# Tokenizer preparation of a vision tower: inputs turned without a doubled copy, ScalarE's exponentials in another order, two products on GpSimd

**Profiler page.** One profiled execution on the slowest core, in us unless ns is written; L12 is line 12 of the kernel. 1 busy time (PEld: TensorE's weight loads), 2 busy tenths in 40 slices (PEclk: granted clock), 3 DMA queues, 4 the chain that ended last, 5 costly groups with the idle time before them and its releaser, 6 DMA issues. The chain is left out here.

```text
span 1590.7 us, 32698 instructions
## 1 busy us (share of the span) xinstructions
PE 1451.4 (91%) x12350; PEld 938.1 (59%) x12350; DVE 1210.0 (76%) x2359; ACT 952.5 (60%) x2340; POOL 587.9 (37%) x612
## 2 busy tenths in 40 slices
PE   3699499999999999999878888699999799999997
PEld 2388267776766677777656666566665344444443
DVE  8898467777777777777715265369998899999996
ACT  7798378787888888787723143378885233233331
POOL 1000145544455555444500000037777533333332
PEclk9699689999999999999987899899999999999999
DMA  3033522333333332333262064457874344444443
GB/s 97 6 91 97 174 82 98 98 106 111 115 111 99 98 98 98 98 106 105 86 219 82 14 213 146 142 172 219 218 209 127 93 96 103 101 98 107 99 100 86
DMA packets 238093, 183.75 MB, mean 116 GB/s; under 512 B 168560, under 2 KB 169968, under 8 KB 237936
## 3 DMA queue, kind: packets, MB, share of 16 engines
q1 hardware_dynamic: 237936, 181.66, 39.8%
HBM read 94.37 MB, written 59.97 MB: 97 GB/s over the span
## 5 line engine op out<-in xcount | busy, mean ns | idle before, releaser
L1218 PE MATMUL al_ps<-w,al_xT 128*128 128x512 f32 (+2 forms) x1024 | 352.6, 498 | 0.0
L1218 PEld LDWEIGHTS al_ps<-w,al_xT 128*128 128x128 f32 x1024 | 193.1, 194 | 127.5 <-issue 107.3
L2376 POOL TENSOR_TENSOR ff_zq<-ff_z,ff_back 128x1024 bf16<-128x1024 fp8e4 x64 | 122.5, 1915 | 210.9 <-DVE ff_z L2400 210.9
L2342 ACT ACTIVATE ff_sg<-af_ps 128x1024 f32<-128x1024 f32 x64 | 65.5, 1024 | 148.8 <-PE af_ps L2425 148.8
L911 POOL TENSOR_TENSOR al_qv<-al_qv,al_qe 128x512 f32<-128x512 f32 x48 | 63.1, 1314 | 220.7 <-PE al_ps L1281 220.7
L2425 PE MATMUL af_ps<-wuT,xqT 128*128 128x512 bf16 x512 | 122.4, 382 | 6.8 <-DVE ff_z L2392 4.9
L2446 PE MATMUL af_ps<-wdT,ff_zT 128*128 128x512 bf16 x512 | 122.4, 382 | 5.6 <-DMA ff_zT<-ff_zq 5.6
L2425 PE MATMUL af_ps<-wgT,xqT 128*128 128x512 bf16 x512 | 121.9, 381 | 1.8 <-ACT ff_sg L2342 1.8
L2196 PE MATMUL af_ps<-ag_w,ag_aT 128*128 128x512 f32 x256 | 112.6, 593 | 1.7 <-ACT af_ps L2032 1.7
L896 POOL TENSOR_TENSOR al_qk<-al_r 128x512 f32<-128x512 f32 x64 | 82.4, 1288 | 69.3 <-DVE al_r L1093 69.0
L1045 ACT ACTIVATE al_p<-al_ps,al_mx 128x64 f32<-128x64 f32 x512 | 107.8, 355 | 0.0
(11 more groups left out here) (329 smaller groups left out, 3269.4 us busy)
## 6 DMA issues: line engine op xcount, KB each, us to landing
al_hx<-h_s SPq DMA_DIRECT2D x36, 256.0 KB, 2.7
o_s<-al_o SPq DMA_DIRECT2D x32, 272.0 KB, 2.2
h_s<-tk_w SPq DMA_DIRECT2D x16, 512.0 KB, 3.8
v_s<-al_v SPq DMA_DIRECT2D x32, 256.0 KB, 2.3
k_s<-al_kT SPq DMA_DIRECT2D x32, 256.0 KB, 2.4
q_s<-al_qT SPq DMA_DIRECT2D x32, 256.0 KB, 2.7
lt_k<-k_s SPq DMA_DIRECT2D x16, 512.0 KB, 4.9
lt_v<-v_s SPq DMA_DIRECT2D x16, 512.0 KB, 3.7
```

Of the source, the lines that this page charges most:

```text
L1218: ins = pe.matmul(out, xT[:, T, k], w[:, k, cols], start=False, stop=True, skip_group_check=True)
L2376: pool.tensor_tensor(zq[:, u].rearrange("p (k s) -> p k s", s=QB), z8[:, u].rearrange("p (k s) -> p k s", s=QB), back[:, u, :, None].to_br ...
```

**Starting point.**

| what | us |
|---|---|
| median of three runs | 1595.02 |
| profiled execution, its own time | 1592.48 |
| span of its trace | 1590.7 |
| stretch from 34.00 to 46.50: VectorE busy / ScalarE busy / GpSimd busy | 12.40 / 10.98 / 4.95 |
| stretch from 46.50 to 66.00: VectorE busy / ScalarE busy / GpSimd busy | 14.91 / 16.45 / 0.00 |
| stretch from 66.00 to 100.00, in the pipeline: VectorE busy / TensorE busy | 32.53 / 33.27 |

**Computes.**

```python
# x: (16, 256, 64, 2); log_dt (256,), B_ri (256, 64, 2), inv_A_real, A_imag (256, 64); L = 512
C = x[..., 0] + 1j * x[..., 1]
B = B_ri[..., 0] + 1j * B_ri[..., 1]
A = -jnp.exp(inv_A_real) + 1j * A_imag
dt = jnp.exp(log_dt)
dtA = A * dt[:, None]
Ct = B[None] * C / (1.0 - dtA / 2) * dt[:, None]
dA_log = jnp.log((1.0 + dtA / 2) / (1.0 - dtA / 2))
V = jnp.exp(dA_log[:, :, None] * jnp.arange(L))
h = 2.0 * jnp.einsum('chn,hnl->chl', Ct, V).real
...
h = h + attention(layernorm(h))
h = h + ffn(layernorm(h))
```

**Modification.** The inputs are turned straight from the loaded rows: each quarter is turned twice on TensorE, once into partitions 0 to 63 and once into 64 to 127, so that the doubled copy on ScalarE goes; the two halves of x have a semaphore each, and these turns now stand ahead of the turns of the parameters. On ScalarE three of the sixteen evictions of the inputs stand ahead of the arctangent, and the exponential and the two sines for the coefficients (`WA`, `W`) now stand behind the first eight `decays` instead of ahead of all of them. Two of VectorE's products for `Pb` go to GpSimd. The decay transfers no longer wait for the other parts, and the semaphores are split accordingly.

```diff
@@ -175,7 +175,8 @@
 
         dup4 = L[:, 0, 0, 0:8].rearrange("p t (q e m) -> p (t q) e m", q=1, e=1).rearrange(
             "p (q a) e m -> p q a (e m)", a=2)
-        xdup = ER[:, 0:2 * BATCH * 4].rearrange("p (r a c e) n -> p r a c (e n)", r=2, a=2, c=BATCH)
+        T0, T1 = nat[:, 0:16].rearrange("p k a n -> p (k a n)").rearrange("p (t b) -> p t b", b=8), WA
+        ORDER = [(ri, 4 * q, a) for a in range(2) for ri in range(2) for q in range(4)]
 
         def c(name):
             a, b = CAT[name]
@@ -185,8 +186,9 @@
         tau = c("tau")
 
         s_ld = sem("tk_ld")
-        s_x = sem("tk_xld")
-        s_xd = sem("tk_xdup")
+        s_x = [sem(f"tk_xld{a}") for a in range(2)]
+        s_gain = sem("tk_gain")
+        s_half = sem("tk_half")
         s_act = sem("tk_act")
         s_nat = sem("tk_natd")
         s_tr = sem("tk_tr")
@@ -204,6 +206,7 @@
         s_pb = sem("tk_pbd")
         s_lead = sem("tk_lead")
         s_col = sem("tk_col")
+        s_ones = sem("tk_ones")
         s_parts = sem("tk_parts")
         s_turnw = sem("tk_turnw")
         s_turn = sem("tk_turn")
@@ -233,7 +236,7 @@
             sp.dma_start(bri[:], A["L0_tok_B_ri"].rearrange("(a p) n r -> p a n r", p=P)).then_inc(s_ld, 16)
             for a in range(2):
                 sp.dma_start(xin[:, a], A["x"][:, a * P:(a + 1) * P].rearrange("c p n r -> p c (n r)")
-                             ).then_inc(s_x, 16)
+                             ).then_inc(s_x[a], 16)
             bias, gate0 = A["L0_attn_b_qkv"], 2 * D + D // 2
             sp.dma_start(K.bias_rows[:, 0:gate0], bias[0:gate0].partition_broadcast(P)).then_inc(K.s_bias, 16)
             sp.dma_start(K.bias_rows[:, gate0 + H:], bias[gate0:].partition_broadcast(P)).then_inc(K.s_bias, 16)
@@ -242,14 +245,14 @@
             sp.wait_ge(s_dparts, PARTS)
             for i in range(PARTS):
                 sp.dma_start(turn_d[PARTS + i].rearrange("(a p) n -> p a n", p=P), dpart[i]).then_inc(s_decayw, 16)
-            sp.wait_ge(s_parts, PARTS)
-            for i in range(PARTS):
-                sp.dma_start(turn_d[i].rearrange("(a p) n -> p a n", p=P), part[i]).then_inc(s_turnw, 16)
             sp.wait_ge(s_decayw, 16 * PARTS)
             for i in range(PARTS):
                 for e in range(2):
                     sp.dma_start(decay[CH * i:CH * i + CH, :, e],
                                  turn_d[PARTS + i].rearrange("(c t) n -> t c n", t=CH)).then_inc(s_decay, 16)
+            sp.wait_ge(s_parts, PARTS)
+            for i in range(PARTS):
+                sp.dma_start(turn_d[i].rearrange("(a p) n -> p a n", p=P), part[i]).then_inc(s_turnw, 16)
             sp.wait_ge(s_turnw, 16 * PARTS)
             sp.wait_ge(s_lead, 6)
             for i in range(PARTS):
@@ -273,27 +276,19 @@
 
             act.wait_ge(s_nat, 1)
             act.activation(nat[:, 10], nat[:, 9], ACT.Ln).then_inc(s_act, 1)
+            def inputs(k):
+
+                ri, c0, a = ORDER[k]
+                act.wait_ge(s_xtr, k + 1)
+                act.activation(X[:, ri, a * P:(a + 1) * P, c0:c0 + 4],
+                               ps[(k + 2) % 8].rearrange("p (q t) -> p t q", q=4), ACT.Copy).then_inc(s_ev, 1)
+
+            for k in range(3):
+                inputs(k)
             act.wait_ge(s_nat, 2)
             act.activation(nat[:, 11], nat[:, 12], ACT.Arctan).then_inc(s_act, 1)
-
-            act.wait_ge(s_x, 32)
-            for ri in range(2):
-                for a in range(2):
-                    src = xin[:, a].rearrange("p c (n r) -> p c n r", r=2)[:, :, :, ri]
-                    for e in range(2):
-                        ins = act.activation(xdup[:, ri, a, :, e * NST:(e + 1) * NST], src, ACT.Copy)
-                    ins.then_inc(s_xd, 1)
-            for k in range(16):
-                ri, q, a = k // 8, k % 4, (k % 8) // 4
-                act.wait_ge(s_xtr, k + 1)
-                act.activation(X[:, ri, a * P:(a + 1) * P, 4 * q:4 * q + 4],
-                               ps[(k + 2) % 8].rearrange("p (q t) -> p t q", q=4), ACT.Copy).then_inc(s_ev, 1)
-
-            act.wait_ge(s_wph, 1)
-            act.activation(WA, WA, ACT.Exp).then_inc(s_wsn, 1)
-            for w in range(2):
-                act.wait_ge(s_wph, 2 + w)
-                act.activation(W[:, w], W[:, w], ACT.Sin, scale=-TWO_PI, bias=tau[:, 1 + w:2 + w]).then_inc(s_wsn, 1)
+            for k in range(3, 16):
+                inputs(k)
 
             def decays(ch):
 
@@ -336,11 +331,16 @@
                         "p (t a) -> p t a", t=8), ACT.Copy)
                 ins.then_inc(hs_ready, 1)
 
-            act.wait_ge(s_xd, 4)
-            for ch in range(NCH):
+            for ch in range(NCH // 2):
                 decays(ch)
-                if ch == NCH // 2:
-                    rounded(0)
+            act.wait_ge(s_wph, 1)
+            act.activation(WA, WA, ACT.Exp).then_inc(s_wsn, 1)
+            for w in range(2):
+                act.wait_ge(s_wph, 2 + w)
+                act.activation(W[:, w], W[:, w], ACT.Sin, scale=-TWO_PI, bias=tau[:, 1 + w:2 + w]).then_inc(s_wsn, 1)
+            for ch in range(NCH // 2, NCH):
+                decays(ch)
+            rounded(0)
             sines(0)
             rounded(1)
             for ch in range(NCH):
@@ -369,12 +369,18 @@
             pool.tensor_copy(dpart[2], drest).then_inc(s_dparts, 1)
             pool.wait_ge(s_dparts, 3)
             pool.wait_ge(s_parts, PARTS)
-            pool.memset(col[64:65], 1.0).then_inc(s_col, 1)
+            pool.memset(col[64:65], 1.0).then_inc(s_ones, 1)
             pool.wait_ge(s_wph, 2)
             for g in lead:
                 pool.memset(g[0:64], 0.0).then_inc(s_lead, 1)
                 pool.memset(g[64:65, :, 0], 0.25).then_inc(s_lead, 1)
                 pool.memset(g[64:65, :, 1], 0.0).then_inc(s_lead, 1)
+            pool.wait_ge(s_gain, 1)
+            pool.wait_ge(s_wsn, 2)
+            pool.tensor_tensor(T0, W[:, 0], WT, ALU.mult).then_inc(s_half, 1)
+            pool.wait_ge(s_gain, 2)
+            pool.wait_ge(s_wsn, 3)
+            pool.tensor_tensor(T1, W[:, 1], WT, ALU.mult).then_inc(s_half, 1)
 
         @block.vector
         def _(dve):
@@ -485,17 +491,17 @@
             g_im = par[:, 3, :, None].to_broadcast([P, TOK, 8])
             dve.wait_ge(s_wph, 3)
             dve.wait_ge(s_wsn, 1)
-            st.mark(dve.tensor_tensor(WB, WA, g_re, ALU.mult))
-            st(dve.tensor_tensor(WA, WA, g_im, ALU.mult))
-            dve.wait_ge(s_wsn, 2)
-            st.mark(dve.tensor_tensor(Pb[:, 0], W[:, 0], WB, ALU.mult))
+            dve.tensor_tensor(WT, WA, g_im, ALU.mult).then_inc(s_gain, 1)
+            dve.tensor_tensor(WB, WA, g_re, ALU.mult).then_inc(s_gain, 1)
+            dve.wait_ge(s_gain, 2)
             dve.wait_ge(s_wsn, 3)
-            st(dve.tensor_tensor(WT, W[:, 1], WA, ALU.mult))
-            st.mark(dve.tensor_tensor(Pb[:, 0], Pb[:, 0], WT, ALU.add))
-            st(dve.tensor_tensor(Pb[:, 1], W[:, 1], WB, ALU.mult))
-            st(dve.tensor_tensor(WT, W[:, 0], WA, ALU.mult))
-            dve.tensor_tensor(Pb[:, 1], Pb[:, 1], WT, ALU.subtract).then_inc(s_pb, 1)
-            dve.wait_ge(s_pb, 1)
+            st.mark(dve.tensor_tensor(Pb[:, 1], W[:, 1], WB, ALU.mult))
+            st(dve.tensor_tensor(Pb[:, 0], W[:, 0], WB, ALU.mult))
+            dve.wait_ge(s_half, 1)
+            dve.tensor_tensor(Pb[:, 1], Pb[:, 1], T0, ALU.subtract).then_inc(s_pb, 1)
+            dve.wait_ge(s_half, 2)
+            dve.tensor_tensor(Pb[:, 0], Pb[:, 0], T1, ALU.add).then_inc(s_pb, 1)
+            dve.wait_ge(s_pb, 2)
             dve.wait_ge(s_ev, 16)
 
             for ch in range(NCH):
@@ -515,24 +521,26 @@
         @block.tensor
         def _(pe):
 
+            pe.wait_ge(s_ld, 80)
+            for k in range(16):
+                ri, c0, a = ORDER[k]
+                pe.wait_ge(s_x[a], 16)
+                if k >= 8:
+                    pe.wait_ge(s_ev, k - 7)
+                for j in range(4):
+                    x = xin[:, a, c0 + j].rearrange("p (n r) -> p n r", r=2)[:, :, ri]
+                    pe.transpose(ps[(k + 2) % 8][0:NST, j * P:(j + 1) * P], x, ident)
+                    ins = pe.matmul(ps[(k + 2) % 8][NST:P, j * P:(j + 1) * P], x, ident, start=True, stop=True)
+                ins.then_inc(s_xtr, 1)
+            pe.wait_ge(s_ev, 16)
             pe.wait_ge(s_nat, 3)
             for a in range(2):
                 for q in range(4):
                     ins = pe.transpose(ps[a][:, q * P:(q + 1) * P], dup4[:, q, a], ident)
                 ins.then_inc(s_tr, 1)
-            for k in range(16):
-                ri, q, a = k // 8, k % 4, (k % 8) // 4
-                pe.wait_ge(s_xd, ri * 2 + a + 1)
-                if k >= 8:
-                    pe.wait_ge(s_ev, k - 7)
-                elif k >= 6:
-                    pe.wait_ge(s_par, k - 5)
-                for j in range(4):
```

(9 more changed lines are left out.)

**Outcome.** The kernel now needs 4.2% more time.

The changed kernel takes 1660.88 us, the median of four runs (1658.17 to 1662.07). Before took 1593.91 us in the same comparison, a ratio of 1.0422 with a 95% interval from 1.0395 to 1.0448: 67 us slower. The range that was forecast ended at 1611.

A forecast was written before the change was run, and what follows sets the result against it. The preparation's chain, with WA's exponential held on ScalarE, was to start product R near 74.6 us instead of 65.1; the pipeline moves by 9.5 us, passed on by a barrier, from 1593.91 measured before to 1605 us forecast, between 1601 and 1611.

The forecast's parts named there:

- If the turns of the inputs, now ahead of the parameters' turns, run late on TensorE, some microseconds come on top: In the preparation on TensorE: a possible extra of some microseconds if the input turns run late, on top of 9.5 us.
- the sum: Preparation up to the pipeline: product R starts near 74.6 us instead of 65.1, so the pipeline moves by 9.5 us.
- The exponential over WA is held until the lead rows have landed, and begins at 53.2 us: On ScalarE: it stands behind decays 3 to 7, which wait for lead rows at 46.51 us; ends 55.1, not 35.7.
- GpSimd's products take 4.7 us each, and VectorE's go on at 2.29 beside them: Preparation's products: GpSimd's run from 58.4 to 67.8 us, and VectorE's last addition ends near 70.1.
- the 4.6 us that it was to save: On VectorE before the pipeline: two of its eight 2.29 us operations go away, 4.6 us.
- The change gives one table load of ScalarE: On ScalarE before the pipeline: the change saves one table load; no separate size given.
- Taking away the doubled copy moves nothing: On ScalarE before the pipeline: the doubled copy went beside VectorE's chain, so removing it moves nothing.

**Why the prediction was wrong.**

The direction was right, the size was not: 10 us were forecast and 67 came. The main cause is the way in which TensorE now turns the inputs from the loaded rows: transposes and plain matmuls in turns, an order in which it also stayed at the lower of its two clock levels for the whole preparation. The loss is measured here by the start of the next stage, a clear on GpSimd: 167.1 us before, 235.6 with the change, 68.5 later. With the old turns alone put back (doubled copy, one transpose each, the parameters' turns first, the evictions behind the arctangent), the next stage began at 184.4 us, so the turns cost 51.2 of the 68.5 us. The inputs are turned in sixteen quarters of four inputs each. With the same instructions of a quarter in another order, two changes of kind instead of eight, the next stage began at 199.9 us: the order alone is worth 35.7 us. The other 15.5 us lie in turning straight from the rows, ahead of the parameters, even so: VectorE's copy of the turned parameters began at 39.38 us in that kernel and at 23.34 with the old turns. A quarter then took 1.61 us instead of 3.92; with plain matmuls alone, 0.87.

What the eight changes cost has two parts, told apart by two kernels between.

| order of a quarter's inputs | changes | first quarter, us | later quarters, us | next stage starts at, us |
|---|---|---|---|---|
| the change: transpose, matmul, in turns | 8 | 3.92 | 3.92 | 235.6 |
| runs of two | 4 | 3.22 | 1.90 | 203.7 |
| runs of four | 2 | 2.90 | 1.61 | 199.9 |
| plain matmuls alone | 0 | 1.74 | 0.87 | 189.1 |

A change costs 0.15 to 0.17 us: (1.90 - 1.61) / 2 in the later quarters, (3.22 - 2.90) / 2 in the first, and (3.92 - 2.90) / 6 for the six changes more of the changed kernel. By this estimate that is 0.9 to 1.0 us of the 2.31 us between eight changes and two. The rest, 1.3 to 1.4 us a quarter in fifteen quarters or some 20 of the 35.7 us, is TensorE's clock. With eight changes a transpose took 430 ns (median) for all of 62 us; with two changes it took 273. Two stretches with the granted clock in the last column but two (us from start, length, then busy us and instructions of TensorE, its weight load, VectorE, ScalarE, GpSimd; granted clock, DMA share, GB/s), one of the changed kernel and one of that with two changes:

```profile
40.00:60.00 20.00, 20.00 (x63) 8.80 (x62) 0.00 (x0) 2.99 (x5) 0.00 (x0) 1.00 0.00 0
```
```profile
20.00:30.00 10.00, 10.00 (x76) 7.80 (x75) 6.71 (x24) 3.60 (x7) 2.42 (x6) 1.00 0.21 33
```

TensorE counts as fully busy in both, but one got 3.2 instructions done in a microsecond (63 in 20 us) and the other 7.6. The 1.00 of the changed kernel is no measurement: its trace has no clock record ahead of 139.0 us, and the view prints 1.00 where there is none. What the level was, other matmuls tell. The first six that make the exponents' arguments, before and with the change (count, then busy us and mean ns of one):

```profile
L542 PE MATMUL tk_ps<-tk_nat,tk_l 48*128 48x512 bf16 x6 | 1.5, 378 | 1.3 <-ACT tk_x L289 1.3
```
```profile
L550 PE MATMUL tk_ps<-tk_nat,tk_l 48*128 48x512 bf16 x6 | 2.7, 627 | 0.8 <-DVE tk_par L474 0.8
```

Before, these six ran at a recorded clock of 1.00, the upper level of 2.4 GHz. The same matmuls that ran later in the kernel before, from 47.5 us on at a recorded 0.50, the lower level of 1.2 GHz, took 631 ns (median). The 627 ns of the changed kernel are those of the lower level. In each kernel the first clock record, of 1.00, starts where one kind of instruction quickens (the old transposes from 421 to 273 ns): at 26.1 us before, at 14.6 us with two changes, 14.3 with four, 14.9 with plain matmuls alone, TensorE being at work all the while from its first instruction on. With eight changes it starts at 139.0 us, in the pipeline's matmuls (timeline of the changed kernel):

```profile
134.81 3.68 PE L580 MATMUL tk_ps<-tk_l,tk_w 128*64 128x128 f32 x32 [8.40 <-DVE tk_w L519]
...
139.23 1.97 PE L580 MATMUL tk_ps<-tk_l,tk_w 128*64 128x128 f32 x32
```

So the changed kernel ran all its turns at the lower level. That the order of the instructions kept it there is shown by the kernels with two and four changes; why eight changes do and four do not, no run tells.

The Trainium skill's page "Perfetto Trace Analysis", section "Transposes", says that a logical transpose should use the transpose and not a standard matmul. Within this stream the trace has it the other way: replacing the transposes by plain matmuls brought a quarter from 3.92 to 0.87 us. Here the measurement decides. The old turns, one full-width transpose for both halves, are faster still: with them put back, the 64 transposes took 7.84 us, 0.49 a quarter.

Point by point:

- *"If the turns of the inputs, now ahead of the parameters' turns, run late on TensorE, some microseconds come on top"*: this is the step that failed. The place was named, but no price was worked out, and the sum has the turns at nothing. They took 62.7 us (sixteen times 3.92) where the old ones took 7.84, and since the parameters' turns were now behind them, VectorE idled 42.62 us. In all they cost 51.2 us.
- *The exponential over WA is held until the lead rows have landed, and begins at 53.2 us*: right. With the old turns put back it began at 53.13, and its sines ended at 60.3, as said. With the old turns and with all products on VectorE, taking five decays from ahead of it moved the first product R from 78.26 to 64.90 us, and the next stage from 179.9 to 166.2. The hold cost 13.7 us; 9.5 was the forecast for the whole change, with GpSimd's help counted in.
- *GpSimd's products take 4.7 us each, and VectorE's go on at 2.29 beside them*: the price was near, the overlap was wrong, by 7 us. With the old turns put back GpSimd's took 5.50 and 6.55 us and VectorE's 5.80 and 6.59, the waits for one another included, and the last addition ended at 77.2 us, not at 70.1. The four products ran one after another: from the end of VectorE's operation ahead of it, a product of GpSimd took about 4.35 us (an estimate: 59.66 to 64.00 and 66.19 to 70.55). Taken back to VectorE, the two made the next stage start 4.5 us earlier, so moving them lost as much as the 4.6 us that it was to save.
- *The change gives one table load of ScalarE*: it does not. The traces have six table loads in the preparation before and six with the change. No term of the sum rests on it.
- *Taking away the doubled copy moves nothing*: not tested by itself. With the doubled copy and the old turns in place, three decays ahead and the products on VectorE, the next stage began at 166.2 us against 167.1 before.

Taken back one after another, the pieces are 51.2 (turns), 4.5 (products on GpSimd) and 13.7 (hold), less 0.9 us for what was left; they add up to 68.5 us by construction. The forecast's own sum, put right in its two wrong steps, comes to 67.8 us against 68.5 measured: 9.5, 51.2 for the turns and 7.1 for the products. The Trainium skill's page "SBUF — State Buffer", section "Who interferes with whom", says that a VectorE instruction with two inputs in SBUF contends with a GpSimd instruction that reads SBUF, that the port pair they share is an exclusive lock, and that the order of issue decides who blocks. The trace agrees: VectorE's product, begun at 60.39 us, ended 2.2 us after GpSimd's ended at 64.0, and 2.29 us is what it takes alone.

**What to carry to other kernels.**

Don't let fp32 transposes and plain matmuls take turns on TensorE: group them by kind, or use one kind. Don't read "busy" as working, nor a printed clock as recorded: count the instructions of a stretch, and compare one kind of matmul across kernels. Before work moves ahead of a wait in one engine's order, follow what that work itself waits for; five exponentials put ahead of one cost 13.7 us, because their arguments came behind a transfer. And an elementwise product of two SBUF inputs given to GpSimd while VectorE does the like takes VectorE's time as well: price the pair one after another.

**What the runs showed of the hardware that wasn't expected.**

- A change between an fp32 transpose and a plain fp32 matmul, on 64 columns each, costs 0.15 to 0.17 us on TensorE. With eight changes to twelve instructions TensorE, counted as busy for all of 62 us, stayed at the lower clock level (430 ns a transpose); with four or two changes the upper level (273 ns) came at 14.3 and 14.6 us, after work from 10.2 and 10.3 us on. In the kernel before, a stream of fp32 transposes alone reached the upper level at 26.1 us.
- Ahead of a trace's first clock record the printed 1.00 is not the level: in the changed kernel matmuls that take 378 ns at a recorded 1.00 took 627 there.
- Plain fp32 matmuls that take turns between the two column halves run at 55 ns an instruction (0.87 us by 16) at the upper level and at twice that, 109 ns (1.74 by 16), ahead of it, though each takes 273 ns from start to end at the upper level.
- VectorE's and GpSimd's products of two SBUF inputs exclude one another: 2.29 us alone became 5.80 and 6.59.
